# A graph layer and a mixture of experts on one core: the TensorE body in another order, and 24 more expert tiles beside the last window's sums

**Profile.** How to read it: one execution, slowest core, us unless ns; L and a number is a source line. 1 busy time by engine, 2 the same in 40 slices (tenths; PEclk the granted TensorE clock), 3 DMA queues, 4 the chain that set the end, 5 groups by cost and what they waited for, 6 DMA issues and landing times. The chain is left out here.

```text
span 3448.5 us, 69528 instructions
## 1 busy us (share of the span) xinstructions
PE 1954.3 (57%) x11945; PEld 1259.1 (37%) x11946; DVE 1487.8 (43%) x4639; ACT 982.4 (28%) x2429; POOL 2168.1 (63%) x2005
## 2 busy tenths in 40 slices
PE   0144466666666666766666666565455454335565
PEld 0022244444444444444444444333232221113444
DVE  7745554454545544445544454353333141112311
ACT  5412333333333333323332233132130110001333
POOL 3465535755566576676777777777777777774222
PEclk9977788888888888888888788787676675556799
DMA  7534323433344344343444444444444433332232
GB/s 233 176 108 139 117 70 94 103 94 89 94 104 105 97 109 100 94 116 102 111 112 104 114 120 112 112 117 112 111 115 110 105 109 109 96 107 67 60 55 32
DMA packets 272164, 365.05 MB, mean 106 GB/s; under 512 B 98842, under 2 KB 212250, under 8 KB 271518
## 3 DMA queue, kind: packets, MB, share of 16 engines
q0 software_dynamic: 114672, 260.63, 30.1%
q10 hardware_dynamic: 68830, 64.68, 6.3%
q1 hardware_dynamic: 88016, 33.23, 3.7%
HBM read 272.84 MB, written 85.52 MB: 104 GB/s over the span
## 5 line engine op out<-in xcount | busy, mean ns | idle before, releaser
L631 POOL DMA_INDIRECT ring<-normed_rows,idx_now x1568 | 1569.3, 1001 | 559.9 <-issue 437.8
L775 PE MATMUL psum<-ring,onehot 128*128 x1968 | 640.2, 469 | 625.3 <-PEq L771 607.3
L775 PEld LDWEIGHTS psum<-ring,onehot 128*128 x1968 | 216.9, 111 | 1001.8 <-issue 886.3
L647 POOL DMA_INDIRECT out<-ys,node x207 | 340.6, 1645 | 322.3 <-POOLq L646 254.5
L901 PE MATMUL psum<-xhi,w1hi 128*128 128x128 f16 x1656 | 411.3, 254 | 224.7 <-PEq L896 222.5
L1109 ACT ACTIVATE g<-psum,fb1s 128x128 f32<-128x128 f32 x828 | 237.3, 367 | 1032.9 <-ACTq L1107 1021.5
L1293 DVE TENSOR_TENSOR onehot<-iota_k,dst_f 128x512 f32 x492 | 342.1, 696 | 299.1 <-DVEq L1290 289.3
L901 PE MATMUL psum<-xlo,w1hi 128*128 128x128 f16 x1656 | 406.2, 251 | 0.0
L901 PE MATMUL psum<-xhi,w1lo 128*128 128x128 f16 x1656 | 402.2, 248 | 0.8
L637 POOL DMA_INDIRECT routed_rows<-rows,pos x200 | 204.8, 1024 | 308.7 <-POOLq L653 253.3
L1532 DVE TENSOR_TENSOR hid_lo<-g,hid_hi 128x512 f16<-128x512 f32 x207 | 143.4, 693 | 355.2 <-DVEq L1531 352.7
(11 more groups left out here) (201 smaller groups left out, 2767.6 us busy)
## 6 DMA issues: line engine op xcount, KB each, us to landing
tile_in<-routed_rows ACTq DMA_DIRECT2D x207, 136.0 KB, 2.3
ring<-normed_rows,idx_now POOLq DMA_INDIRECT x1568
xin<-in_x SPq DMA_DIRECT2D x10, 1280.0 KB, 8.8
normed_rows<-pair SPq DMA_DIRECT2D x10, 1280.0 KB
xw<-in_x ACTq DMA_DIRECT2D x25, 512.0 KB, 4.1
out<-y ACTq DMA_DIRECT2D x25, 512.0 KB
ys<-in_ffn_W ACTq DMA_DIRECT2D x16, 512.0 KB, 3.9
idx_now<-in_src_cols SPq DMA_DIRECT2D x398, 2.0 KB
```

The source lines that it names most:

```text
L631: pool.indirect_dma_start(ring[:, (g * U + j) * 2 * D:(g * U + j + 1) * 2 * D], None, table, bass.IndirectOffsetOnAxis(ap=idx_now[:, g, j: ...
L647: pool.indirect_dma_start(out, bass.IndirectOffsetOnAxis(ap=node[:, q:q + 1], axis=0), ys[:, q, :], None, compute_op=ALU.add).then_inc(add ...
L775: ins = pe.matmul(agg(bank), onehot[:, bass.ds(at + j * P, P)], ring[:, bass.ds(row + j * 2 * D, 2 * D)], start=start and j == 0, stop=False)
```

**Starting point.**

| | before |
|---|---|
| median of 3 runs (lowest to highest) | 3449.76 us (3445.33 to 3456.67) |
| profiled execution | 3450.22 us, span 3448.5 us |
| busy PE / DVE / ACT / POOL | 1954.3 / 1487.8 / 982.4 / 2168.1 us |
| gathers into the ring (POOL) | 1568, 1569.3 us busy |
| additions to the output (POOL) | 207, 340.6 us busy |
| rows sent to the lists (POOL) | 200, 204.8 us busy |

**Reference program.**

```python
def layer(x, src, dst):                                  # x: 12500 x 256, f32
    h = layernorm(x)
    agg = segment_sum(h[src], dst, num_segments=12500)   # 200,000 gathered rows
    z = relu(((1 + eps) * h + agg) @ W1 + b1) @ W2 + b2
    x = x + relu(layernorm(z + h) * gamma + beta)
    xn = layernorm(x) * fgamma + fbeta
    logits = xn @ Wr + br                                # 8 experts
    top_vals, top_idx = top_k(logits, 2)
    w = softmax(top_vals)                                # spread over the 8 experts as w_full
    y = 0
    for e in range(8):                                   # FFN W1[e]: 256 x 512, W2[e]: 512 x 256
        y = y + (gelu(xn @ fW1[e] + fb1[e]) @ fW2[e] + fb2[e]) * w_full[..., e, None]
    return x + y

dst = (12500 * uniform(200000) ** 2.0).astype(int32)     # low nodes receive the most edges
```

**Modification.** In each body, TensorE sums window 4b+2 first and routes after that (slot 1, before: slot 0), and turns the normalized rows in slot 31, behind the sum of window 4b+5 (before: slots 28 and 29, ahead of it). VectorE and ScalarE follow that order. TensorE computes fewer addresses in registers. The last body is written out of the loop: its last window is summed in parts, 11 batches among the 8 tiles and one batch beside each tile of a flush of 24 tiles, which now comes ahead of the last graph layer and route. GpSimd puts an addition after each gathered batch there, and the last route is followed by 15 tiles (before: 8 and 23).

```diff
-TAIL = 23
+FLUSH, TAIL = 24, 15
+EARLY = 4
...
@@ GpSimd, after the loop of gathers (which now ends at the cut of the last step)
+            pool.reg_load(n_before, rounds[0:1, FFN_FROM + 2:FFN_FROM + 3])
+            n = pool.snap(n_before, min_val=0, max_val=1 << 20)
+            for r in range(EARLY):
+                with pool.If(n > r):
+                    for g in range(G):
+                        gather_batch(g)
+                        if r + g > 0:
+                            tile_added()
+                        add_tile(g)
+                    pool.nop()
+            with pool.If(n > EARLY):
+                with pool.Fori(EARLY, n):
+                    for g in range(G):
+                        gather_batch(g)
+            for r in range(EARLY):
+                with pool.If(n <= r):
+                    for g in range(G):
+                        if r + g > 0:
+                            tile_added()
+                        add_tile(g)
+                    pool.nop()
+            tile_added()
             wait_places()
             for n in range(2 * WPS):
-                add_tile(n)
                 send(n)
-                tile_added()
-            for m in range(NT + TAIL):
+            for m in range(TAIL):
                 add_tile(m % NT)
                 tile_added()
...
@@ TensorE: addresses (the same in expert_out and sum_batch)
                     for k in range(KD):
+                        here = pe.snap(at + (k * H + c * P))
                         for w, v in ((w1hi, xhi), (w1lo, xhi), (w1hi, xlo)):
-                            ins = pe.matmul(f1(m)[:, c * P:(c + 1) * P], w[:, bass.ds(at + (k * H + c * P), P)],
+                            ins = pe.matmul(f1(m)[:, c * P:(c + 1) * P], w[:, bass.ds(here, P)],
...
@@ TensorE: body
                     if n == 0:
+                        pe.wait_ge(z_ready, 1)
+                        pe.sem_inc(z_ready, -1)
+                        sum_edges(4 * b + 2, 0)
                         if not prepares(b):
                             pe.wait_ge(tab_pe, 1)
                             pe.sem_inc(tab_pe, -1)
-                        route()
+                    if n == 3:
+                        gnn1(0, mB, mB_free)
                     if not prepares(b):
                         tiles(n)
                     if n == 1:
-                        pe.wait_ge(z_ready, 1)
-                        pe.sem_inc(z_ready, -1)
-                        sum_edges(4 * b + 2, 0)
+                        route()
+                        turn_z(0, mB, mB_free)
                     if n == 2:
-                        turn_z(0, mB, mB_free)
                         rank_rows()
                     if n == 4:
-                        gnn1(0, mB, mB_free)
                         sum_edges(4 * b + 3, 1)
...
-                    if n == 28:
+                    if n == 31:
                         turn_x(0, mA, mA_free)
-                    if n == 29:
                         turn_x(1, mB, mB_free)
...
+            def more_tiles(count, beside):
                 pe.wait_ge(tab_pe, 1)
                 pe.sem_inc(tab_pe, -1)
                 turn_tile(0)
-                for m in range(TAIL):
+                for m in range(count):
                     expert_in(m)
-                    if m + 1 < TAIL:
+                    beside()
+                    if m + 1 < count:
                         turn_tile(m + 1)
                     if m > 0:
                         expert_out(m - 1)
-                expert_out(TAIL - 1)
+                expert_out(count - 1)
+                pe.sem_inc(tab_free, 1)
+
+            def last_body():
+                k = WINDOWS - 1
+                for n in range(SLOTS):
+                    ...
+                    if n == 4:
+                        sum_part(k, 1, 4, True, False)
+                    if n == 6:
+                        gnn2(0, mB, mB_free)
+                    if n > 4 and n % 3 == 0 and n <= in_slot(NT - 1):
+                        sum_part(k, 1, 1, False, False)
+                more_tiles(FLUSH, lambda: sum_part(k, 1, 1, False, False))
+                sum_part(k, 1, None, False, True)
+                turn_z(1, mB, mB_free)
+                gnn1(1, mB, mB_free)
+                gnn2(1, mB, mB_free)
+                turn_x(0, mA, mA_free)
+                turn_x(1, mB, mB_free)
+
+            def tail():
+                last_body()
+                pe.sem_inc(batch_used, G)
+                route()
+                rank_rows()
+                more_tiles(TAIL, lambda: None)
...
@@ VectorE: body
                 for n in range(SLOTS):
-                    if n == 0:
-                        top_two()
-                    if n == 1:
-                        choose()
-                        gates()
-                    if n == 2:
-                        places()
                     if prepares(b):
                         prepare(b, n)
                     else:
                         tiles(n)
+                    if n == 1:
+                        top_two()
+                        choose()
+                    if n == 2:
+                        gates()
+                        places()
```

More of the change, by code:

```diff
@@ L39 @@
 NT = 8
-TAIL = 23
+FLUSH, TAIL = 24, 15
+EARLY = 4
 FFN_FROM = 3
-XS_ROWS = E * CAP + TAIL * P
+XS_ROWS = E * CAP + FLUSH * P
 SLOTS = 32
@@ L49 @@
 RSQRT_SEED = float(0x5F3759DF)
-assert TAIL * P <= 2 * P * (WINDOWS - 4 * (STEPS - FFN_FROM + 1) + 4) + E * (P - 1)
+assert FLUSH * P > 2 * P * WPS * (STEPS - 1) - NT * P * (STEPS - 1 - FFN_FROM + 1) + E * (P - 1) - P
+assert FLUSH % NT == 0 and (TAIL + 1) * P > 2 * P * WPS + E * (P - 1)
 def rsqrt_seed(dve, chain, y, var, tmp):
@@ L426, in _ @@
                 dve.tensor_copy(rounds[:, 0:1], cut_f[:, 1, STEPS - 1:STEPS])
-                dve.tensor_tensor(rounds[:, FFN_FROM + 1:FFN_FROM + 2], cut_f[:, 1, STEPS - 1:STEPS],
+                dve.tensor_tensor(rounds[:, FFN_FROM + 1:FFN_FROM + 2], cut_f[:, 2, STEPS - 1:STEPS],
                                   cut_f[:, 2, FFN_FROM:FFN_FROM + 1], ALU.subtract)
+                dve.tensor_tensor(rounds[:, FFN_FROM + 2:FFN_FROM + 3], cut_f[:, 1, STEPS - 1:STEPS],
+                                  cut_f[:, 2, STEPS - 1:STEPS], ALU.subtract)
                 cap = at_f[:, SERVES, :]
@@ L574, in gnn_moe_kernel @@
         opeps_ready = sem("opeps_ready")
-        flush_ready = sem("flush_ready")
-        flush_in = sem("flush_in")
+        flush_ready, last_flush_ready = sem("flush_ready"), sem("last_flush_ready")
+        flush_in, last_flush_in = sem("flush_in"), sem("last_flush_in")
         x_dma = [sem(f"x_dma{s}") for s in range(2)]
@@ L596, in steps @@
             body(STEPS - 2, 0)
-            body(STEPS - 1, 1)
             tail()
-        def is_last(b):
-            return isinstance(b, int) and b == STEPS - 1
         def prepares(b):
@@ L611, in turn_slot @@
         def turn_slot(m):
-            return 2 if m == 0 else 3 * m + 1
+            return 1 if m == 0 else 3 * m + 1
         def in_slot(m):
@@ L753, in _ @@
                 sp.wait_ge(idx_in[g], 16)
-            sp.wait_ge(flush_ready, 1)
-            sp.sem_inc(flush_ready, -1)
+            sp.wait_ge(last_flush_ready, 1)
+            sp.sem_inc(last_flush_ready, -1)
             for e in range(E):
@@ L764, in _ @@
             held, spare = pe.alloc_register("held"), pe.alloc_register("spare")
-            left, now, expert = (pe.alloc_register(n) for n in ("left", "now", "expert"))
-            pe.reg_mov(held, G - 1)
+            left, now = pe.alloc_register("left"), pe.alloc_register("now")
+            expert = [pe.alloc_register(f"expert{n}") for n in range(2)]
+            RSTEP, OSTEP = U * 2 * D, U * P
+            pe.reg_mov(held, (G - 1) * RSTEP)
             pe.reg_mov(spare, 0)
@@ L779, in sum_batch @@
                 ins.then_inc(onehot_free, 1)
-                pe.reg_add(spare, spare, 1)
-                pe.reg_alu(spare, spare, G - 1, ALU.bitwise_and)
+                pe.reg_add(spare, spare, OSTEP)
+                pe.reg_alu(spare, spare, G * OSTEP - 1, ALU.bitwise_and)
             def sum_new(bank, n):
@@ L786, in sum_new @@
                     pe.sem_inc(batch_ready, -1)
-                    pe.reg_add(held, held, 1)
-                    pe.reg_alu(held, held, G - 1, ALU.bitwise_and)
+                    pe.reg_add(held, held, RSTEP)
+                    pe.reg_alu(held, held, G * RSTEP - 1, ALU.bitwise_and)
                     sum_batch(bank, False)
@@ L892, in expert_in @@
             def expert_in(m):
[L893 to L894 removed]
+                pe.reg_load(expert[m % 2], tab[0:1, 1, m:m + 1])
+                at = pe.snap(pe.snap(expert[m % 2], min_val=0, max_val=E - 1) * (KD * H))
                 pe.wait_ge(xlo_ready, 1)
@@ L955, in body @@
             def body(b, s):
-                last = is_last(b)
                 if isinstance(b, int) and b == FFN_FROM - 1:
@@ L985, in body @@
```

(187 more changed lines are left out.)

27 lines of the change are left out of this document (9 added, 18 removed).

**Estimate beforehand.** GpSimd was taken as the limit in the last window's gathers. Gathers to 3196, chain to 3261, then 26, 80 and 11 us gave 3378; 25 us off for the bodies gave 3353 us, 8 in 10 between 3285 and 3405.

**Outcome.** New time over old: 0.989, so faster.

| | before | after |
|---|---|---|
| median | 3447.92 us (4 runs) | 3410.24 us (4 runs, 3407.67 to 3412.7) |
| profiled execution, span | 3450.22 us, 3448.5 us | 3409.51 us, 3407.2 us |
| ratio to before, 95% interval | | 0.989 (0.9877 to 0.9904) |

The kernel became 38 us faster, 1.1%. The forecast was 3353 us, with a range that ended at 3405.

The account below looks back on a forecast made before the run.

Parts of the forecast that it names:

- The bodies: Loop ahead of the tail: earlier route saves GpSimd waits, later route costs 1 or 2 us a body from 1900; 25 us net off.
- TensorE's 34.8 us of waiting before the route: In the bodies, 700 to 1900 us: TensorE's wait ahead of the route, 34.8 us, should go.
- The way to the other side: Route behind window 4b+2's sum: GpSimd waits 8 us for places in 22 bodies, 176 us, giving 3554 us; slower 0.08.
- the likeliest sum: Whole kernel: 3378 us after the tail's gain, less 25 us net for the bodies, gives 3353 us.
- Cheaper addresses help a little: In the bodies: computing fewer addresses was to help a little, with no size of its own.
- its 88.6 us of waiting: In the bodies, 700 to 1900 us: TensorE's wait for turned rows, 88.6 us, mostly moves to the sum ahead.
- The tail's mechanism: Kernel's end: 32 of 39 tiles move under the gathers, 15 follow the route; ends at 3378 us, 72 us less.
- a pair of batch and addition: Last window's gathers: batch 5.0 us plus addition about 1.9 us, 6.9 us a pair; 24 additions cost 46 us.
- The chain without tiles between its steps: Tail after the gathers: graph layer, norms and route without tiles between take 65 us instead of 84, to 3261.

**Why the prediction was wrong in size.**

Faster was right: 38 us were measured. 97 us had been forecast, and the measured 3410 us lie above the range. By stretches of the two traces (us):

| stretch | before | forecast | after |
|---|---|---|---|
| start to the first addition of the last step's sends | 2935.6 | 2910.6 | 2949.0 |
| to the last gather | 214.6 | 260.6 | 267.0 |
| to the first send after the last route | | 65 | 67.1 |
| to the first addition after it | | 26 | 33.6 |
| 14 more additions | | 80 | 79.5 |
| to the end | | 11 | 11.0 |

**The main cause of the outcome.** The tail's overlap makes the kernel faster, and the late route takes more than half of all gains back. With the new last body and tail alone, the kernel took 3404.94 us where before took 3454.62 us, 50 us less. The cheaper addresses on top of it made 3375.6 us, and the turn of the rows behind the sum of window 4b+5 made 3352.76 us. The last piece, the route behind the sum of window 4b+2 with what follows it, brings the ratio to before from 0.9715 back to 0.989, 60 us. Putting only the route and VectorE's choice back ahead of the sum, with all else as changed, gave a ratio of 0.9767: 42 of the 60 us hang on that one place. What a part is worth was measured in this one order of adding them.

The traces show by which path. The means of ten bodies between 700 and 1900 us, in us, counted from the end of VectorE's last instruction on a body's normalized rows:

| kernel | route begins | ranks | first send to the lists | from there to the next body's normalized rows |
|---|---|---|---|---|
| before | 12.4 | 23.5 | 26.5 | 75.9 |
| new tail alone | 12.3 | 23.2 | 26.2 | 76.3 |
| and cheaper addresses | 11.7 | 22.2 | 25.2 | 75.9 |
| and the late turn of the rows | 11.3 | 21.3 | 24.4 | 75.9 |
| and the late route: the changed kernel | 19.1 | 24.2 | 27.4 | 76.0 |
| changed kernel, route and choice put back | 11.2 | 21.1 | 25.5 | 75.9 |

The last column hardly moves. What a part does to a body is what it does to the time from the normalized rows to the first send, and there the late route costs 3.0 us. With the route and the choice put back the ranks are early again, but the first send still comes 1.1 us later than with the whole old route, because VectorE waits for the first tile's low half and for a tanh, both behind the sum, before it takes the ranks; that is where the other 18 of the 60 us can lie.

**The bodies are the step that failed.** The prediction took 25 us off for them, and they took 13 us more, which is 38 of the 54 us between forecast and trace. (From the first body's sends to those of the last body in the loop the changed kernel takes 22 us more, about 1 us a body; the start ahead of them is 6 us shorter in its trace.) The prediction itself held that an earlier route is worth time, because GpSimd waits for places. Yet it counted as a gain that TensorE's 34.8 us of waiting before the route would go, and charged the route's later start only where GpSimd is full, at 1 or 2 us a body. That wait did not have to go: in the fastest kernel measured, which has the old route, TensorE still waits 32.9 us before it. The reorder did take it from the route's line, but by starting the route 6.7 us later, and the ranks' wait rose from 9.5 to 32.9 us, which now wait for VectorE's top two and choice. These had run beside the sum, and behind it they stand open: the ranks came 2.19 us after the end of the sum before and come 5.79 us after it now, in the mean of twelve bodies. The cost does not need a full GpSimd. Between 700 and 1900 us GpSimd waits for the places that come of the ranks, and one such wait is 14.5 us in the changed kernel (174.0 us in 12 waits), 12.9 before (155.1 in 12), and 10.8 with the old route and all other parts (119.2 in 11).

**The way to the other side was the right mechanism at the wrong size.** The prediction named it, the route behind the sum making GpSimd wait for places, priced it at 8 us in each of 22 bodies, and left it out of the likeliest sum. It measured 3 us a body between 700 and 1900 us and 60 us in all, against the kernel with the old route and all other parts. It did not turn the sign only because the tail and two other parts gained 98 us.

**Two gains were too low.** "Cheaper addresses help a little" is 29 us; the ranks come 1.0 us earlier in a body. The late turn of the rows was held to move its 88.6 us of waiting to the sum ahead of it. The wait did move: the sums' wait rose from 81.6 to 165.3 us between 700 and 1900 us when the turn alone was put late, which is about all of it. Yet 19 us were gained, and GpSimd's wait for places fell from 143.0 us in 12 waits to 119.2 in 11. The same ten bodies show what the prediction left out, the work behind the wait: without the two turns ahead of it the sum of window 4b+5 ended 7.2 us after the normalized rows instead of 8.8, and of these 1.6 us 0.8 were left at the ranks and at the first send.

**The tail's mechanism held, with 16 us mis-sized.** Of the 32 additions 24 run between the gathers, as forecast, and the rhythm of 14 more tiles was 79.5 us where 80 had been forecast. The gathers took 52.5 us longer where 46 had been put down: a pair of batch and addition takes 7.20 us in the mean of 23 (3051.69 to 3217.27 us), not 6.9, and 2.55 us went to a wait for places. The stretch from the first send to the first addition took 33.6 us instead of 26; what in it took longer is open. The chain without tiles between its steps was 67.1 us where 65 had been forecast.

The Trainium skill (Perfetto Trace Analysis, Optimization Strategy) says that where the most contended engine changes over time, interleaving those regimes may help besides work within each. This case agrees: the new tail alone, which puts the additions of 24 of the tiles that had followed the gathers among them, took 50 us off.

**What to carry to other kernels.**

When a producer on one engine is moved behind a long operation to take its wait away, look at what the other engine did in the shadow of that operation. A chain that ran beside a sum becomes open latency when its input is issued after the sum, and the wait comes up again at its consumer. A wait on an engine is worth removing only if something later comes earlier by it: here what counted was the time to GpSimd's first send, and the wait before the route did not hold that up. Where parts of one change act on the same loop, read them one at a time: here a net change of +1 us a body hid a cost of 3 us and gains of about 2.

**What the runs showed of the hardware that had not been expected.**

**Register work for addresses can cost time although the matmuls take no longer.** With TensorE computing fewer addresses in registers the kernel took 29 us less, 3375.6 us against 3404.94, although the 24 matmuls of an expert's first layer take as long with the cheaper addresses as without (2.0 us from the first start to the last, in the median of some 140 tiles, in both). In the mean of ten bodies the ranks came 22.2 us after the normalized rows instead of 23.2. That run changed several things at once: the addresses of the sums and of both layers, a register load from SBUF on TensorE that was dropped, and a multiplication in a register ahead of each of VectorE's one-hots. Which of them gives the time is not shown.

**An addition to HBM costs GpSimd very different times by what stands beside it.** In the eight additions that follow the last gather of the changed kernel, each waits for the one before:

```profile
3231.68 1.56 POOL L647 DMA_INDIRECT out<-ys,node  x1 [3.20 <-POOLq L646]
3236.41 1.56 POOL L647 DMA_INDIRECT out<-ys,node  x1 [3.18 <-POOLq L646]
```

That is 4.7 us for one. Between gathers the same addition costs 7.20 less 5.0 us, 2.2 us, since four gathers are issued while it lands.
